# Shorter lags between the stages of an attention unit, and another order around the second attention

## What was changed

Shared tables and lags. `CROSS_FROM` is the step at which the cross-attention begins; `QUERIES` gives the steps at which its queries are made.

```diff
 TAIL = 7
-CROSS_FROM = 22
+CROSS_FROM = 20
...
                 units = a["upb"] * B
-                total += {"qk_ps": 2 * 4, "qk_hi": 2 * 4, "qk": 2 * 4, "stacked": 16 * 12, "parked": 16 * 4,
+                total += {"qk_ps": 2 * 4, "qk_hi": 2 * 4, "qk": 2 * 4, "stacked": 16 * 12, "parked": 16 * 2,
...
-        QUERIES = {19: [(0, 0), (0, 1)], 23: [(1, 0)], 25: [(1, 1)], 27: [(2, 0)], 29: [(2, 1)], 31: [(3, 0)], 33: [(3, 1)]}
+        QUERIES = {15: [(0, 0)], 16: [(0, 1)], 19: [(1, 0)], 21: [(1, 1)], 23: [(2, 0)], 25: [(2, 1)], 27: [(3, 0)], 29: [(3, 1)]}
         def query_place(q, cc):
-            return bank(cc, 256) if q == 0 else PS[:, 5, 256:512]
+            return bank(1, 256) if (q, cc) == (0, 1) else PS[:, 5, 256:512]
...
+        def value_ring(c, half):
+            return 4 if c["n"] == "a1" else 2
...
                 return PS[:, 5, 256:512]
-            return bank((2 if stage == 3 and b < 4 else {0: 6, 2: 4, 3: 6}[stage]) + b % 2, 256)
+            return bank({0: 6, 2: 4, 3: 2}[stage] + b % 2, 256)
```

```diff
                     ts = slice(half * HF, (half + 1) * HF)
-                    sp.wait_ge(S("att_qk_hi"), past(c, "qk_hi") + 4 * (half + 1))
-                    sp.wait_ge(S("att_qk"), past(c, "qk") + 4 * (half + 1))
-                    for part in range(4):
-                        sp.dma_start(scr[part, :, ts].rearrange("(c p) t -> p c t", p=P),
-                                     c["pair"][:, part, :, ts]).then_inc(S(f"att_parked{half}"), 16)
-                    sp.wait_ge(S(f"att_parked{half}"), past(c, "parked") + 64)
-                    stack_rows(scr, QS, (0, 0, 1), c, ts, f"att_stacked{half}")
-                    stack_rows(scr, c["KS"], (2, 3, 2), c, ts, f"att_stacked{half}")
+                    for n, w in enumerate(first_products(c, half)):
+                        sp.wait_ge(S("att_qk_hi"), past(c, "qk_hi") + 4 * half + 2 * (n + 1))
+                        sp.wait_ge(S("att_qk"), past(c, "qk") + 4 * half + 2 * (n + 1))
+                        for part in (2 * w, 2 * w + 1):
+                            sp.dma_start(scr[part, :, ts].rearrange("(c p) t -> p c t", p=P),
+                                         c["pair"][:, part, :, ts]).then_inc(S(f"att_parked{half}{w}"), 16)
+                    for w in first_products(c, half):
+                        sp.wait_ge(S(f"att_parked{half}{w}"), past(c, "parked") + 32)
+                        stack_rows(scr, (QS, c["KS"])[w], ((0, 0, 1), (2, 3, 2))[w], c, ts, f"att_stacked{half}")
```

GpSimd:

```diff
-                for t in steps(run, 15):
+                for t in steps(run, 11):
...
                         if c is CROSS:
-                            pool.wait_ge(S("xmask"), 1)
+                            pool.wait_ge(S("xmask"), 2)
...
                                             ALU.subtract).then_inc(S("att_lm"), 1)
-                    c, b = batch_at(run, t, 12)
+                    c, b = batch_at(run, t, 8)
...
                         rstd_of(STAGE[c["n"]] + 1, b)
-                    c, b = batch_at(run, t, 13)
+                    c, b = batch_at(run, t, 10)
...
                         add_row(CROSS, 4, b)
-                    c, b = batch_at(run, t, 14)
+                    c, b = batch_at(run, t, 10)
```

ScalarE:

```diff
                     for w in first_products(c, half):
-                        if c is SELF1 and half == 0 and w == 0:
-                            for b in range(4, B):
-                                high_part(3, b)
                         for cc in range(DC):
...
                                          bias=bcol[:, c["qb"], 2 * w + cc:2 * w + cc + 1]).then_inc(S("att_qk_hi"), 1)
+                    if c is SELF1 and half == 0:
+                        for b in range(4, B):
+                            high_part(3, b)
...
                 if run is SECOND:
-                    act.wait_ge(S("att_parked0"), past(SELF1, "parked") + 64)
-                    act.wait_ge(S("att_parked1"), past(SELF1, "parked") + 64)
-                for t in steps(run, 18):
+                    for half in range(NH):
+                        for w in range(2):
+                            act.wait_ge(S(f"att_parked{half}{w}"), past(SELF1, "parked") + 32)
+                for t in steps(run, 13):
...
                         act.wait_ge(S("w_ax"), 16)
-                        act.wait_ge(S("vc"), 2)
+                        act.wait_ge(S("vc"), 3)
...
                             cross_queries(q, cc)
-                    c, b = batch_at(run, t, 9)
+                    c, b = batch_at(run, t, 7)
...
                                      ACT.Copy).then_inc(S("att_attT"), 1)
-                    c, b = batch_at(run, t, 15 if run is FIRST else 16)
+                    c, b = batch_at(run, t, 11 if run is FIRST else 12)
...
                                          ACT.Exp, scale=c["sc"]).then_inc(S("att_exp"), 1)
-                    c, b = batch_at(run, t, 14)
+                    c, b = batch_at(run, t, 10)
```

VectorE, preparation of the second attention and the attention loop:

```diff
                             normalise(3, b)
-                    else:
-                        low_parts(first_products(c, half)[1])
+                    low_parts(first_products(c, half)[1])
...
                         to = VS[:, b, :, 0:dv]
-                        of = bank(4 + b % 2, D).rearrange("p (h e) -> p h e", h=16)
+                        of = bank(4 + b % value_ring(c, half), D).rearrange("p (h e) -> p h e", h=16)
...
                                             ALU.add).then_inc(S("att_v"), 1)
-                    if half_done and half == 0:
-                        low_parts(first_products(c, half)[1])
...
-            def cross_values():
-                link(v.memset(VCz, 0.0))
-                v.memset(VC[:, :, :, 8:16], 1.0).then_inc(S("vc"), 1)
-                dve.wait_ge(S("vx"), 1)
-                v.tensor_copy(VC[:, :, :, 0:8], VX[:, :, :].rearrange("p b (h e) -> p b h e", h=8)).then_inc(S("vc"), 1)
-                dve.wait_ge(S("b_ax"), 16)
-                link(v.tensor_tensor(xmask[:, :, :], mk8[:, :, :],
-                                     mq8[:, :].unsqueeze(1).broadcast_to([P, B, P]), ALU.max))
-                v.tensor_scalar(xmask[:, :, :], xmask[:, :, :], NEG, None, ALU.mult).then_inc(S("xmask"), 1)
+            def cross_values(part):
+                if part == 0:
+                    v.memset(VCz, 0.0).then_inc(S("vc"), 1)
+                elif part == 1:
+                    dve.wait_ge(S("vc"), 1)
+                    v.memset(VC[:, :, :, 8:16], 1.0).then_inc(S("vc"), 1)
+                    dve.wait_ge(S("vx"), 1)
+                    v.tensor_copy(VC[:, :, :, 0:8], VX[:, :, :].rearrange("p b (h e) -> p b h e", h=8)).then_inc(S("vc"), 1)
+                elif part == 2:
+                    dve.wait_ge(S("b_ax"), 16)
+                    v.tensor_tensor(xmask[:, :, :], mk8[:, :, :],
+                                    mq8[:, :].unsqueeze(1).broadcast_to([P, B, P]), ALU.max).then_inc(S("xmask"), 1)
+                else:
+                    dve.wait_ge(S("xmask"), 1)
+                    v.tensor_scalar(xmask[:, :, :], xmask[:, :, :], NEG, None, ALU.mult).then_inc(S("xmask"), 1)
...
             def attention(run):
-                for t in steps(run, 18):
-                    c, u = unit_at(run, t, 7)
+                for t in steps(run, 10):
+                    c, u = unit_at(run, t, 6)
...
                                         ALU.mult).then_inc(S("att_att"), 1)
-                    done, b = batch_at(run, t, 12)
+                    done, b = batch_at(run, t, 8)
...
                         variance(b)
-                    c, b = batch_at(run, t, 13)
+                    c, b = batch_at(run, t, 9)
...
                         normalise(STAGE[c["n"]] + 1, b)
-                    if run is SECOND and t == 3:
-                        cross_values()
+                    if run is SECOND and t in (1, 3, 5, 7):
+                        cross_values(t // 2)
```

VectorE, tail of the first layer's experts:

```diff
                 for t in range(4):
-                    b = 4 * half + t
-                    dve.wait_ge(S("x_flat"), b + 1)
-                    update(b, 2, summed(half, t))
+                    flat_update(half, t)
+            def flat_update(half, t):
+                b = 4 * half + t
+                dve.wait_ge(S("x_flat"), b + 1)
+                update(b, 2, summed(half, t))
...
                     cross_keys()
-                if i == HALF_DONE[0] + 4:
-                    half_done(0)
-                if i == HALF_DONE[0] + 5:
+                if HALF_DONE[0] + 2 <= i < HALF_DONE[0] + 6:
+                    dve.wait_ge(S("down0"), HALF_DONE[0] + 1)
+                    flat_update(0, i - HALF_DONE[0] - 2)
+                if i == HALF_DONE[0] + 6:
                     for b in range(4):
```

TensorE:

```diff
                     for b in range(4 * half, 4 * half + 4):
-                        if b >= 2:
-                            pe.wait_ge(S("att_v"), past(c, "v") + b - 1)
+                        ring = value_ring(c, half)
+                        if b >= ring:
```

(26 more changed lines are left out.)

## The program it belongs to

```python
x = x + L0_attn(layernorm(x))            # causal, 16 heads of 16       ("first attention")
x = x + L0_long_convolution(layernorm(x))
x = x + L0_experts(layernorm(x))         # 2 shared + 16 routed, dense
x = x + L1_attn(layernorm(x))            # causal, 16 heads of 16       ("second attention")
x = x + L1_cross_attn(layernorm(x))      # 32 query heads of 8, 8 key heads, two masks
x = x + L1_experts(layernorm(x))         # 32 experts of capacity 40 + shared

def attn(X, Wq, bq, Wk, bk, Wv, bv, Wo, bo):
    Q = (X @ Wq.T + bq).reshape(B, S, H, d_head) * scale
    K = (X @ Wk.T + bk).reshape(B, S, H, d_head) * scale
    V = (X @ Wv.T + bv).reshape(B, S, H, d_head)
    scores = jnp.einsum('bqhd,bkhd->bhqk', Q, K)
    scores = jnp.where(causal[None, None], scores, -jnp.inf)
    attn = jax.nn.softmax(scores.astype(jnp.float32), axis=-1)
    out = jnp.einsum('bhqk,bkhd->bqhd', attn, V).reshape(B, S, D)
    return out @ Wo.T + bo
```

## Where the time went without the edit

| | us |
|---|---|
| median of 3 runs (lowest, highest) | 670.08 (663.7, 672.96) |
| the profiled execution's own time | 667.44 |
| span of its profile | 665.7 |
| TensorE busy (matmul) | 582.2, 87% |
| VectorE busy | 367.1, 55% |
| GpSimd busy | 304.7, 46% |
| ScalarE busy | 259.7, 39% |
| mean granted TensorE clock | 0.941 of full |

### One profiled run, no edit

One profiled execution on the slowest core, in us unless ns is written; L12 is line 12 of the kernel. 1 busy time (PEld: TensorE's weight loads), 2 busy tenths in 40 slices (PEclk: granted clock), 3 DMA queues, 4 the chain that ended last, 5 costly groups with the idle time before them and its releaser, 6 DMA issues. The chain is left out here.

```text
span 665.7 us, 14122 instructions
## 1 busy us (share of the span) xinstructions
PE 582.2 (87%) x5411; PEld 365.7 (55%) x5411; DVE 367.1 (55%) x825; ACT 259.7 (39%) x544; POOL 304.7 (46%) x384
## 2 busy tenths in 40 slices
PE   4979999998599999999764698768999987899898
PEld 3435666544356666656542365535656656356577
DVE  3435665899545564534752656446676742954241
ACT  1213552100565666634441254514555543304340
POOL 2508752989645453310350576449788843300000
PEclk8888999999599999999998789979999989899999
DMA  6199418000025323313019985011130030004711
GB/s 242 63 159 176 176 56 348 1 0 1 0 69 164 107 96 102 105 60 104 4 36 175 117 131 194 9 33 41 45 101 2 4 143 2 1 0 163 265 35 63
DMA packets 32995, 59.81 MB, mean 90 GB/s; under 512 B 4011, under 2 KB 24509, under 8 KB 30881
## 3 DMA queue, kind: packets, MB, share of 16 engines
q1 hardware_dynamic: 32069, 56.65, 31.2%
q10 hardware_dynamic: 860, 2.26, 1.0%
HBM read 50.95 MB, written 6.63 MB: 86 GB/s over the span
## 5 line engine op out<-in xcount | busy, mean ns | idle before, releaser
L1275 PE MATMUL PS<-R 128*128 128x256 f16 (+6 forms) x2072 | 205.5, 268 | 5.2 <-DVE R L1145 3.2
L1275 PEld LDWEIGHTS PS<-R 128*128 128x128 f16 (+5 forms) x2072 | 133.2, 104 | 87.6 <-issue 51.6
L1068 DVE TENSOR_REDUCE mx<-PS 128x4 bf16<-128x512 f32 x128 | 82.4, 686 | 53.8 <-PE PS L1275 42.5
L774 ACT ACTIVATE R<-PS 128x512 f32<-128x512 f32 x128 | 69.5, 595 | 90.9 <-PE PS L1275 90.9
L565 POOL TENSOR_TENSOR R<-mx,causal 128x512 bf16<-128x512 bf16 x64 | 65.4, 1043 | 68.2 <-DVE mx L1068 52.9
L1275 PE MATMUL PS<-xnT,R 128*128 128x512 f16 (+1 forms) x348 | 85.1, 385 | 1.4 <-ACT xnT L687 1.4
L565 POOL TENSOR_TENSOR R<-mx,R 128x512 bf16<-128x512 bf16 x64 | 65.6, 1047 | 23.4 <-PE PS L1275 12.9
L1136 DVE TENSOR_TENSOR R<-R,wr 128x512 f32<-128x512 f32 (+1 forms) x46 | 33.9, 737 | 59.0 <-ACT R L852 59.0
L852 ACT ACTIVATE R<-PS,small 128x512 f32<-128x512 f32 (+1 forms) x50 | 34.3, 687 | 57.7 <-PE PS L1275 57.7
L1275 PEld LDWEIGHTS PS<-xnT,R 128*128 128x128 f16 (+1 forms) x348 | 34.3, 100 | 33.4 <-issue 2.5
L516 POOL TENSOR_SCALAR veps<-mv 128x1 f32<-128x1 f32 (+1 forms) x30 | 7.2, 240 | 89.0 <-DVE mv L936 88.9
(11 more groups left out here) (194 smaller groups left out, 843.5 us busy)
## 6 DMA issues: line engine op xcount, KB each, us to landing
R<-in_experts_dram SPq DMA_DIRECT2D x6, 1536.0 KB, 9.3
R<-qk_scr SPq DMA_DIRECT2D x48, 128.0 KB, 6.2
qk_scr<-R SPq DMA_DIRECT2D x16, 256.0 KB, 4.2
wr<-g_scr SPq DMA_DIRECT2D x16, 256.0 KB, 3.3
R<-in_w_dram SPq DMA_DIRECT2D x1, 3200.0 KB, 18.5
R<-in_w_dram SPq DMA_DIRECT2D x1, 3168.0 KB, 11.3
R<-in_toe_dram SPq DMA_DIRECT2D x1, 2048.0 KB, 15.8
wr<-g_scr SPq DMA_DIRECT2D x10, 192.0 KB, 2.8
```

Of the source, the lines that this page charges most:

```text
L774: s.activation(PTm[:, n % 4, 4 * k:4 * k + 4, :], bank(2 + (2 * n + k) % 3).rearrange("p (h q) -> p h q", h=4), ACT.Exp, scale=c["sc"]).th ...
L1068: v.tensor_reduce(mx[:, n % 4, 4 * k:4 * k + 4], bank(k).rearrange("p (h k) -> p h k", h=4), AX.X, ALU.max).then_inc(S("att_mx"), 1)
L1275: return nc.tensor.matmul(o_, l, r, start=start, stop=stop)
```

## On the chip

The kernel now needs 3.5% less time.

The changed kernel takes 645.39 us (median of 4 runs, 644.82 to 646.1), the kernel before 669.54 us (4 runs, 663.7 to 672.96). The ratio is 0.9649, 95% interval 0.958 to 0.9718: about 24 us faster, inside the forecast range, 8 us above its likeliest value.

The account below looks back on a forecast made before the run. Not arithmetic but TensorE standing or padding in transitions between stages was taken as the limit where the change acts; 9 + 2 + 10 + 2 + 5 + 5 = 33 us, 670 - 33 = 637 us, range 625 to 650.

Parts of the forecast that it names:

- Drains: After the last cross-attention unit, fewer steps and shorter padding give 5 us; as much after the first attention.
- Preparation: Before the second attention, queries before values, keys and queries parked apart, and four value banks give 9 us.
- expert tail: At the end of the experts, spreading VectorE's additions over the tail gives 2 us.
- 10 + 2 us: Before the cross-attention: about 10 us from earlier queries, about 2 us from building values and mask over four steps.
- this chain: Before the cross-attention, first queries' copy, parking, twelve issues and landing leave TensorE for 10.26 us until the first product.
- The sentence that the order of each stage against the next looks kept: Across the shortened lags, stage order looks kept, so the slower outcome of 682 us was held unlikely.
- The strongest rival named: Shorter lags make TensorE wait 0.7 us in each of 64 units, 45 us, giving 682 us; chance of slower 0.02.
- The queries' path before the cross-attention: Queries made three to four steps earlier, so their path runs under the last self-attention units: about 10 us.

## Looking back

### Why the prediction was right in its direction, and what it missed

The main cause of the gain: two attention drains became shorter through their lags, and the first scores of the two self-attentions came earlier. From the last cross-attention maximum to the router's product it was 26.50 us before and 18.98 after, from the last maximum of the first attention to the convolution 27.58 and 21.33. With all attention loops put back and the rest of the change kept, the kernel took 660.27 us beside 671.42 for the kernel before, and the drains were 26.58 and 27.58 us again. So the loops made about half of the 24 us and the preparation with its parking the other half (ratio 0.9831, 0.9786 to 0.9876).

**Drains: foreseen 5 us each, right in the mechanism and somewhat too small.** They gave 7.5 us, and 6.3 less 2.3 us by which the first attention's units took longer; from the last value product to the router's, the stretch that the forecast read, 16.56 us became 10.59. That this came with the lags and not with the smaller padding of a step is shown for the short lags: with five padding products per empty step again, the kernel took 646.35 us, the same within the noise as with three, and both drains stayed short (21.24 and 19.30 us). With short lags padding only fills a wait that is there anyway. With the long ones it could be part of the path: in the kernel before, the last twenty padding products ahead of the convolution took 2.5 us, and no wait came behind them. Whether three products per step would have shortened the long lags' drain was not run.

**Preparation: foreseen 9 us and 2 us for the expert tail, 8.8 us measured in all.** The stretch from the experts' last up product to the first score maximum fell from 44.83 to 36.05 us. In two other runs with the same preparation, one with the old loops and one with GpSimd's subtraction first, it was 38.86 and 37.82 us, so the gain is 6 to 9 us. The value-bank waits (2.8 us) went, and the wait for the read-back fell from 8.3 to 4.1 us (4.5 to 5.8 in four more runs). The expert tail's term was too large: the wait there fell from 3.2 to 2.4 us. One term was overlooked: parking apart acts on the first attention as well, whose first maximum came 2.8 us earlier. With keys and queries parked together again, all else changed, the kernel took 652.2 us; the first maximum was back at 48.9 us and the wait for the second attention's read-back at 7.1. So in the traces parking apart gives 1 to 3 us in each self-attention. The 6 us or so in the kernel's time are not clear of the noise, and the order of the products and the four value banks were not tested each by itself.

**From the second attention to the cross-attention: foreseen 10 + 2 us, 2.3 us measured. This is the step that failed.** The forecast followed one path, query to transfer to first product, and saw rightly that it would be covered: TensorE's wait for it fell from 5.5 to 0.2 us, and the gap between the second attention's last maximum and the first of the cross-attention from 26.9 to 20.4 us. It did not ask what the earlier stages would push into the second attention's steps, whose 16 units took 52.27 us and not 47.96. The forecast also priced this chain at its whole length, 10.26 us, in which TensorE was busy for 3.42 us, in part with padding. The sentence that the order of each stage against the next looks kept was true for the dependencies and not for the parity: with lags of 12, 13 and 14, GpSimd did the deviation and the subtraction in odd steps and the bias row in even ones; with 8, 10 and 10 all three fall into odd steps. The subtraction came last, and TensorE, whose next transposition needs it, stood 1.5 to 2.3 us for it four times: once among the second attention's score products, twice in the gap behind them, and once among the first cross-attention units. Its granted clock fell afterwards (1.00 to 0.62 at 401 us), so that the same projection took 1.92 us and not 1.03.

That this swallowed most of the missing part was shown by one exchange in GpSimd's order, with the subtraction first: the kernel took 638.18 us and not 645.39, and the stretch 66.08 us, 6.6 us less than the changed kernel's 72.64 and 8.8 less than the 74.90 of the kernel before; the second attention's units were back at 48.51 us. About 3 of the 12 us stay unexplained. The cross-attention's units gained as well (96.63 to 93.05 us). The same exchange in the kernel before moved it to a ratio of 0.9951 only, so the order became dear through the shorter lags. The exchange put the subtraction ahead of both other operations; what the bias row alone cost was not run. The strongest rival named, a wait of 0.7 us in each of 64 units (45 us), had the right mechanism, but in a few steps instead of all: TensorE's waits for the subtraction came to some 8 us, and they ate part of the gain instead of turning it. How much of that cost is wait and how much clock was not separated by a run; in the traces, from just before the first unit to the first cross unit, waits for GpSimd fell by 4.2 us and TensorE's busy time for the same products by 3.9.

The Trainium skill, on its page "TensorE: Matmul & The Clock Gate", section "What's actually happening", says that a gate sets the array's clock by how busy it has been recently. At this place the trace agrees: with TensorE busy for 0.40 of 2 us the next 4 us were granted 0.62 of the full clock on average, between the levels of 1.2 and 2.4 GHz. It did not fall after every wait of this length, as the numbers at the end show.

**The start two steps earlier** is by itself worth nothing that can be measured: begun at step 22 again, with all else changed, the kernel took 647.17 us. The work between the two attentions has to be done on one side of the mark or the other.

**The range was met with some luck.** Of 33 us foreseen 24 came, 22 in the two traces. The queries' path before the cross-attention fell short by 9.7 us and the preparation by 2.2, while the drains gave 3.8 us more than foreseen and the first attention's earlier scores 2.8 us that the forecast had no term for. Longer units and stretches elsewhere, in part noise, took another 6 us. Without the two surpluses, 6.6 us, the time would have been about 652 us, just above the range.

The convolution and the experts' loop took 204.08 us before and 206.23 after; the experts' part of it ran from 140.05 to 143.94 us in the eight traces. The change has VectorE's additions in this loop's last units, from 309.8 us on in the changed kernel, but there the 2 us arose earlier: TensorE was granted 0.57 of its clock from 289 to 293 us. In two other runs with the same experts' code, with the subtraction first and with five padding products, the clock stayed full there, so this loss need not come with the change. Single terms of 2 us are therefore no more than hints.

### What to carry to other kernels

When lags of a software pipeline are shortened, list for each in-order engine which small operations now fall into the same step, and put first the one that another engine's next instruction waits for; keeping every stage behind its producer is not enough. Look for the gain in fill and drain, where a lag is pure delay, and expect steps in the steady part to pay some of it back. A transfer that waits for two results can start with the first; here that shortened the wait for the read-back where it ended last.

### What was not expected of the hardware

In this loop a short wait of TensorE often cost more than its length. After standing 1.66 us up to 401.06 us it was granted 0.62 of its clock for the next 4 us, and four products took 1.92 us in place of 1.03; another wait, of 1.76 us up to 410.95, was followed by 0.66 over 5 us:

```profile
408.00:411.00 3.00, 1.24 (x21) 0.98 (x20) 1.70 (x4) 2.00 (x5) 2.73 (x5) 1.00 0.00 0
411.00:416.00 5.00, 5.00 (x48) 3.71 (x48) 1.31 (x5) 1.23 (x3) 0.00 (x0) 0.66 0.01 3
```

After the wait of 2.31 us among the first cross-attention units, up to 434.05, the next 9 us were granted 0.51:

```profile
434.00:443.00 9.00, 8.95 (x60) 5.45 (x60) 3.53 (x8) 2.46 (x5) 6.01 (x8) 0.51 0.17 46
```

Not every such wait did this. In the kernel before TensorE stood 1.82 us up to 419.35 and 1.58 us up to 450.03, and the clock stayed full:

```profile
419.35:424.00 4.65, 4.13 (x62) 2.99 (x62) 2.20 (x9) 2.51 (x7) 1.69 (x4) 1.00 0.01 4
450.00:455.00 5.00, 4.97 (x60) 3.37 (x62) 2.45 (x7) 2.35 (x5) 4.62 (x6) 1.00 0.01 3
```

And in the changed kernel it fell among the experts' products, with TensorE busy all the time:

```profile
286.00:289.00 3.00, 3.00 (x15) 1.40 (x15) 1.29 (x2) 0.88 (x2) 0.00 (x0) 1.00 0.14 53
289.00:293.00 4.00, 4.00 (x14) 1.58 (x13) 0.00 (x0) 0.19 (x1) 0.00 (x0) 0.57 0.03 9
```

What decides it, these runs do not show.
